# A graph transformer chain on 8 cores: a new static order of every engine's work, and new PSUM banks

## The diff under test

The table of durations that the scheduler works with is replaced: each operation now has two numbers in ns, how long it occupies its engine and when its result can be waited for, with exceptions by stage, and loads have a third, the time on a shared transfer pipe. The scheduler also models that certain operations of VectorE and GpSimd (`SHARED`) do not run beside each other. TensorE may begin at 1.5 us of the model and not at 6.9. The offsets of the ranks are other numbers, now also by operation and stage. The functions that issue the instructions are unchanged; the orders, the banks and the counts of filler matmuls come out differently. The offset lists are left out here.

```diff
-    "SP": {"load": 0.73, "load_adj": 0.37, "load_cols": 0.2, "load_rows": 5.0, "w_load": 0.73, "k_move": 2.0, "store": 1.0},
-    "PE": {"T": 0.43, "k": 1.31, "q": 1.31, "v": 1.31, "S": 0.64, "P": 0.43, "O": 0.29, "o": 1.31, "h": 1.31, "y": 1.31, "qk": 1.31,
-           "S1": 0.43, "P1": 0.22, "u": 1.31, "A": 0.86, "w_mm": 0.86},
-    "ACT": {"T_hi": 0.48, "T_full": 0.48, "k_hi": 0.72, "q_hi": 0.72, "v_hi": 0.48, "v_mid": 0.52, "exp": 1.0, "P_hi": 0.48, "gelu": 0.72,
-            "h_hi": 0.52, "qk_out": 0.7, "exp1": 0.69, "P1_out": 0.26, "u_out": 0.48, "w_hi": 0.52},
-    "DVE": {"bias": 1.33, "edges": 0.73, "stats": 1.15, "apply": 0.65, "T_lo": 0.6, "k_lo": 0.79, "q_lo": 0.79, "v_rest": 0.6, "mask": 0.83,
-            "P_lo": 0.6, "O_out": 0.56, "o_add": 0.7, "y_add": 0.6, "mask1": 0.41, "p_inv": 0.28, "rescale": 0.79,
-            "w_lo": 0.6, "w_col": 0.07, "w_row": 0.34, "widen": 0.39},
-    "POOL": {"consts": 0.85, "zeros": 3.45, "rstd": 0.63, "affine": 2.55, "add_row": 1.23, "v_low": 1.11, "norm": 1.0, "h_lo": 1.23, "w_lo_pool": 1.23},
+    "SP": {"load": (500, 1900), "load_adj": (500, 1900), "load_cols": (500, 1900), "load_rows": (960, 1900), "w_load": (480, 1900),
+           "k_move": (2600, 4800), "store": (500, 2150)},
+    "PE": {"T": (436, 601), "k": (1434, 1599), "q": (1434, 1599), "v": (1434, 1599), "S": (689, 854), "P": (436, 601), "O": (298, 463),
+           "o": (1434, 1599), "h": (1434, 1599), "y": (1434, 1599), "qk": (1434, 1599), "S1": (444, 609), "P1": (218, 383),
+           "u": (1434, 1599), "A": (864, 1029), "w_mm": (888, 1053)},
+    "ACT": {"T_hi": (487, 590), "T_full": (478, 600), "k_hi": (715, 835), "q_hi": (715, 835), "v_hi": (496, 605), "v_mid": (528, 640),
+            "exp": (1000, 1135), "P_hi": (478, 590), "gelu": (715, 830), "h_hi": (524, 630), "qk_out": (760, 840), "exp1": (700, 808),
+            "P1_out": (270, 380), "u_out": (490, 600), "w_hi": (520, 630)},
+    "DVE": {"bias": (1325, 1405), "edges": (1430, 1500), "stats": (1136, 1160), "apply": (643, 725), "T_lo": (600, 685), "k_lo": (786, 868),
+            "q_lo": (786, 868), "v_rest": (602, 680), "mask": (953, 1090), "P_lo": (598, 677), "O_out": (534, 612), "o_add": (790, 870),
+            "y_add": (609, 692), "mask1": (457, 595), "p_inv": (264, 345), "rescale": (792, 870), "w_lo": (600, 682), "w_col": (68, 150),
+            "w_row": (330, 410), "widen": (1530, 1615)},
+    "POOL": {"consts": (850, 980), "zeros": (3440, 3520), "rstd": (790, 740), "affine": (2580, 2640), "add_row": (1230, 1290),
+             "v_low": (1110, 1140), "norm": (1010, 1055), "h_lo": (1230, 1290), "w_lo_pool": (1230, 1290)},
 }
 ENGINE = {name: engine for engine, steps in STEPS.items() for name in steps}
-COST = {name: cost for steps in STEPS.values() for name, cost in steps.items()}
-HOP = {"SP": 2.6, "PE": 0.21, "ACT": 0.1, "DVE": 0.16, "POOL": 0.15}
-OWN_HOP = {"SP": 2.6, "PE": 0.0, "ACT": 0.15, "DVE": 0.13, "POOL": 0.0}
-TABLE_LOAD = 1.3
+STEP = {name: step for steps in STEPS.values() for name, step in steps.items()}
+STEP_IN = {("T_hi", "0"): (722, 825), ("T_hi", "0m"): (722, 825), ("T_lo", "0"): (790, 870), ("T_lo", "0m"): (790, 870),
+           ("qk_out", 4): (490, 600), ("stats", 1): (1860, 1942), ("stats", 2): (1860, 1942), ("stats", 4): (1860, 1942),
+           ("o_add", 0): (600, 680), ("o_add", 3): (600, 680), ("p_inv", 4): (70, 150), ("S1", 4): (888, 1053)}
+MOVED = {"load": 780, "load_adj": 450, "load_cols": 200, "load_rows": 5200, "w_load": 1600}
+HOP = {"SP": 100, "PE": 50, "ACT": 40, "DVE": 40, "POOL": 85}
+SHARED = {"bias": "DVE", "apply": "DVE", "rescale": "DVE", "widen": "DVE", "zeros": "POOL", "affine": "POOL", "add_row": "POOL", "v_low": "POOL",
+          "norm": "POOL", "h_lo": "POOL", "w_lo_pool": "POOL"}
+TABLE_LOAD = 1300
 TABLE = {"exp": "exp", "exp1": "exp", "gelu": "gelu"}
-WARM = 6.9
-SHORT_GAP = 0.6
-FIRST_FILLER, FILLER = 0.43, 0.32
-MADE = 1.4
-SWITCH = 1
-PATIENCE = 0.02
...
-EARLIER = {...}
-EARLIER_IN = {...}
+WARM = 1500
+SHORT_GAP = 600
+FIRST_FILLER, FILLER = 430, 320
+PATIENCE = 20
+EARLIER = {...}
+EARLIER_IN = {...}
+EARLIER_AT = {...}
...
+def step(op):
+    name, s, l, _ = op
+    moved = MOVED.get(name, 0)
+    if name in ("w_load", "w_hi", "w_lo_pool") and JOBS[s][3] == DK:
+        return {"w_load": (480, 1900, 700), "w_hi": (300, 400, 0), "w_lo_pool": (680, 735, 0)}[name]
+    if name == "w_mm" and isinstance(JOBS[s][1], tuple):
+        return 1728, 1893, 0
+    if name == "w_mm" and JOBS[s][0] in ROWED:
+        return 864, 1029, 0
+    return (*STEP_IN.get((name, l), STEP[name]), moved)
+def earlier(op):
+    name, s, l, _ = op
+    if in_stream(op):
+        return EARLIER.get(name, 0) + EARLIER_IN.get((s, l), 0) + EARLIER_AT.get((name, l), 0)
+    return EARLIER.get(name, 0) + EARLIER_IN.get(s, 0) + EARLIER_AT.get((name, s), 0)
 def ordered():
     after = graph()
...
-    cost = {op: COST[op[0]] for op in ops}
+    place = {op: n for n, op in enumerate(ops)}
     engine = {op: ENGINE[op[0]] for op in ops}
-    for op in ops:
-        if op[0] == "w_mm" and isinstance(JOBS[op[1]][1], tuple):
-            cost[op] = 3.5
-        if op[0] == "w_mm" and JOBS[op[1]][0] in ("q0", "k0", "v0"):
-            cost[op] += 0.43
-        if op[0] == "S1" and op[2] == 4:
-            cost[op] *= 2
-        if op[0] == "stats" and op[2] in RESCALED:
-            cost[op] += 0.7
-        if op[0] == "o_add" and op[2] in (0, 3):
-            cost[op] = 0.6
-    def hop(a, b):
-        return (OWN_HOP if engine[a] == engine[b] else HOP)[engine[a]]
+    took = {op: step(op) for op in ops}
     before = {op: [] for op in ops}
     for op, deps in after.items():
         for d in deps:
@@ -304,59 +344,71 @@
     ends = [op for op in ops if not before[op]]
     while ends:
         op = ends.pop()
-        way[op] = cost[op] + max((hop(op, b) + way[b] for b in before[op]), default=0.0)
+        occupied, until, moved = took[op]
+        way[op] = max([occupied] + [until + moved + HOP[engine[b]] + way[b] for b in before[op]])
         for d in after[op]:
             todo[d] -= 1
             if not todo[d]:
                 ends.append(d)
-    rank = {op: way[op] + EARLIER.get(op[0], 0) + EARLIER_IN.get((op[1], op[2]) if in_stream(op) else op[1], 0) for op in ops}
+    rank = {op: way[op] + earlier(op) for op in ops}
     missing = {op: len(deps) for op, deps in after.items()}
     can = [op for op in ops if not missing[op]]
-    free_at, start, end = dict.fromkeys(("SP", "PE", "ACT", "DVE", "POOL"), 0.0), {}, {}
-    bank_free, bank_of, holder = [0.0] * BANKS, {}, {}
+    free_at, start, end = dict.fromkeys(HOP, 0), {}, {}
+    ready = dict.fromkeys(ops, 0)
+    port_free, pipe_free = {"DVE": 0, "POOL": 0}, 0
+    bank_free, bank_of, holder = [0] * BANKS, {}, {}
     free_at["PE"] = WARM
-    table = None
+    table, never = None, 1 << 29
     while can:
         soonest = {}
         for op in can:
-            t = max([free_at[engine[op]]] + [end[d] + hop(d, op) for d in after[op]])
+            t = max(free_at[engine[op]], ready[op])
             if takes_bank(op) and (op[0] != "y" or op[3] == 0):
                 t = max(t, min(bank_free))
             if TABLE.get(op[0], table) != table:
-                t += TABLE_LOAD * SWITCH
+                t += TABLE_LOAD
+            if op[0] in SHARED:
+                t = max(t, port_free["POOL" if SHARED[op[0]] == "DVE" else "DVE"])
             soonest[op] = t
-        lead = min(can, key=lambda op: soonest[op])
+        lead = min(can, key=lambda op: (soonest[op], place[op]))
         limit = soonest[lead] + PATIENCE
-        if limit == float("inf"):
+        if limit >= never:
             raise ValueError("no bank comes free")
-        op = max((o for o in can if engine[o] == engine[lead] and soonest[o] <= limit), key=lambda o: rank[o])
+        op = max((o for o in can if engine[o] == engine[lead] and soonest[o] <= limit), key=lambda o: (rank[o], -place[o]))
         can.remove(op)
-        start[op] = soonest[op]
-        end[op] = free_at[engine[op]] = soonest[op] + cost[op]
+        occupied, until, moved = took[op]
+        t = start[op] = soonest[op]
+        free_at[engine[op]] = t + occupied
+        if op[0] in SHARED:
+            port_free[SHARED[op[0]]] = t + occupied
+        end[op] = t + until
+        if moved:
+            end[op] = pipe_free = max(t + until, pipe_free) + moved
         table = TABLE.get(op[0], table)
         if takes_bank(op):
             if op[0] != "y" or op[3] == 0:
                 n = min(range(BANKS), key=lambda n: bank_free[n])
-                bank_free[n] = float("inf")
+                bank_free[n] = never
                 holder[taker(op)] = n
             bank_of[op] = holder[taker(op)]
         if op in holder:
-            bank_free[holder[op]] = end[op] + HOP[engine[op]]
+            bank_free[holder[op]] = end[op] + HOP["PE"]
         for b in before[op]:
```

(63 more changed lines are left out.)

## The program it belongs to

```python
# x (64, 128, 256), adj (64, 128, 128); layer sizes D = 256, H = 8 heads, FF = 4 * D
# stage 0: pre-norm attention with 8 heads, then an MLP
nx = ln(x, ln1_g, ln1_b)
q, k, v = nx @ wq + bq, nx @ wk + bk, nx @ wv + bv
bias = where(adj > 0, 0.1 * adj * adj, -inf)
x1 = x + softmax(q k^T / sqrt(32) + bias) v @ wo + bo
x = x1 + gelu(ln(x1, ln2_g, ln2_b) @ w1 + b1) @ w2 + b2
# stages 1 and 2: one head, keys of 128 features, twice
for n in range(2):
    q, k = x @ Wq[n].T + bq[n], x @ Wk[n].T + bk[n]
    attn = where(adj == 0, 0, softmax(where(adj == 0, -1e10, q k^T / sqrt(128))))
    x = ln(x + attn x @ Wc[n].T, ln_g[n], ln_b[n])
# stage 3: 8 heads, post-norm;  stage 4: one head of 256 features, post-norm
x = ln(x + softmax(where(adj == 0, -inf, q k^T / sqrt(32))) v @ Wo + bo, gamma, beta)
x = ln(x + softmax(where(adj == 0, -inf, (x @ Wq)(x @ Wk)^T / 16)) (x @ Wv) @ Wo + bo, gamma, beta)
```

## Baseline

| | before |
|---|---|
| device time, median of 3 | 276.62 us |
| span of the profiled execution | 274.4 us (cores: 271.5 to 274.4) |
| TensorE busy | 244.1 us, 89% |
| VectorE busy | 220.4 us, 80% |
| ScalarE busy | 165.1 us, 60% |
| GpSimd busy | 121.5 us, 44% |
| chain that ended last | TensorE 53%, VectorE 33%, issue 6%, ScalarE 4% |

### Its profile

How to read it: one execution, slowest core, us unless ns; L and a number is a source line. 1 busy time by engine, 2 the same in 40 slices (tenths; PEclk the granted TensorE clock), 3 DMA queues, 4 the chain that set the end, 5 groups by cost and what they waited for, 6 DMA issues and landing times.

```text
span 274.4 us, 5731 instructions; the slowest of 8 cores (271.5 to 274.4 us)
## 1 busy us (share of the span) xinstructions
PE 244.1 (89%) x1952; PEld 228.8 (83%) x1952; DVE 220.4 (80%) x771; ACT 165.1 (60%) x423; POOL 121.5 (44%) x113
## 2 busy tenths in 40 slices
PE   7529797998998999999999999999999799899780
PEld 7429687997997999999999999998898699698670
DVE  4697999479949996572559866899999999999865
ACT  1304577168898779565747677664398676824330
POOL 2856666266568413644233430134173221647511
PEclk9958996589999999999999999999999999999996
DMA  5972511536352000000000030011130030000211
GB/s 135 279 219 68 146 33 34 148 85 166 116 155 79 2 0 5 0 2 0 2 0 2 0 81 0 2 38 35 45 76 2 0 79 2 0 2 0 79 39 38
DMA packets 19357, 15.07 MB, mean 55 GB/s; under 512 B 1280, under 2 KB 19200, under 8 KB 19200
## 3 DMA queue, kind: packets, MB, share of 16 engines
q1 hardware_dynamic: 19328, 14.70, 20.3%
HBM read 9.45 MB, written 1.05 MB: 38 GB/s over the span
## 4 chain that ended last, share of the span: by engine, by line
PE 53%; DVE 33%; issue 6%; ACT 4%; DMA 2%; SPq 1%; POOLq 0%; POOL 0%; DVEq 0%
PE bank L670 13%; PE bank L672 12%; PE bank L671 12%; DVE bank L993 6%; PE bank L750 4%; PE bank L777 3%; DVE stats L1050 3%; DVE xn L1062 2%; PE bank L726 2%; DMA adj<-in_adj 2%; DVE x L1132 2%; PE bank L791 2%; DVE p L989 2%; PE bank L857 2%; DVE neg_max L993 2%
## 5 line engine op out<-in xcount | busy, mean ns | idle before, releaser
L993 DVE CUSTOM_DVE_ANT_0 bank<-bank,bias 128x128 f32<-128x128 f32 x152 | 39.2, 319 | 8.1 <-PE bank L840 5.3
L628 POOL TENSOR_TENSOR rstd<-var_eps,minus_half 128x2 f32<-128x2 f32 x24 | 18.8, 785 | 55.9 <-DVE var_eps L1056 55.3
L924 ACT ACTIVATE e<-bank,neg_max 128x128 f32<-128x128 f32 x128 | 36.3, 389 | 9.0 <-DVE neg_max L993 8.9
L648 POOL TENSOR_TENSOR x<-x,rows_all 128x512 f32<-128x512 f32 x16 | 20.5, 1291 | 20.7 <-PE bank L750 16.6
L661 POOL TENSOR_TENSOR hT<-h,hT 128x512 fp32r<-128x512 f32 x16 | 20.7, 1303 | 18.4 <-ACT hT L948 18.1
L670 PE MATMUL bank<-xT,w_w 128*128 128x256 f32 x80 | 23.7, 296 | 0.5 <-DVE xT L989 0.4
L929 ACT ACTIVATE p<-bank 128x512 f16<-128x512 f32 x32 | 19.3, 611 | 5.8 <-PE bank L777 5.7
L670 PE MATMUL bank<-xT,w_k 128*128 128x256 f32 x48 | 14.8, 308 | 8.9 <-DVE xT L1082 8.9
L672 PE MATMUL bank<-xT,w_w 128*128 128x256 f32 x80 | 22.5, 281 | 0.0
L671 PE MATMUL bank<-xT,w_w 128*128 128x256 f32 x80 | 22.5, 281 | 0.0
L989 DVE TENSOR_TENSOR p<-bank,p 128x512 f16<-128x512 f32 x32 | 21.0, 680 | 1.4 <-ACT p L929 1.4
(11 more groups left out here) (133 smaller groups left out, 897.3 us busy)
## 6 DMA issues: line engine op xcount, KB each, us to landing
kD<-kT SPq DMA_DIRECT2D x32, 128.0 KB, 2.8
stage<-in_L_gnn_w SPq DMA_DIRECT2D x8, 256.0 KB, 3.8
rows_all<-in_rows SPq DMA_DIRECT2D x1, 1536.0 KB, 13.1
x<-in_x SPq DMA_DIRECT2D x4, 256.0 KB, 4.6
out<-x SPq DMA_DIRECT2D x4, 256.0 KB, 2.1
adj<-in_adj SPq DMA_DIRECT2D x4, 128.0 KB, 5.0
stage<-in_L_gnn_WcT SPq DMA_DIRECT2D x2, 256.0 KB, 2.9
stage<-in_L_gnn_Wo SPq DMA_DIRECT2D x2, 256.0 KB, 2.8
```

The source lines that it names most:

```text
L628: power = nc.gpsimd.tensor_tensor(rstd[s][:, :], var_eps[s][:, :], minus_half[:, :], ALU.pow)
L648: nc.gpsimd.tensor_tensor(x[s][:, :, :], x[s][:, :, :], row.unsqueeze(1).broadcast_to([P, B, D]), ALU.add).then_inc(row_added.sem, 1)
L924: last = activation(e[:, item(s, l, i) % E_RING, h, :], by_head(u)[:, h], ACT.Exp, scale=-1.0, bias=neg_max[:, b, n:n + 1])
L993: return V.tensor_tensor_reduce(out=scores, in0=scores, in1=mask, op0=ALU.add, op1=ALU.min, scale=-scale, scalar=GREATEST, accum_out=neg)
```

## Expected

The prediction took TensorE to bound the kernel over most of its span, with VectorE the second limit. Its sum was 276.6 - 7 (start) - 2 (end) - 2 (middle) = 265.6 us; it forecast 265.5 us, range 259 to 273 us.

## Timing with the edit

Change in run time: -3.9%.

The new kernel takes 266.38 us (median of 4 runs, 265.26 to 267.0) against 277.15 us before: 10.8 us less, a ratio of 0.9613 with a 95% interval of 0.9569 to 0.9657. The profiled execution has a span of 265.0 us, cores 260.2 to 265.0. In some executions the cores of one die run at a lower clock; a ratio leaves these out, while a median in us is that of all timing runs.

The account below looks back on a forecast made before the run.

Parts of the forecast that it names:

- The hole at the start: First stream's split, behind the second stream's edge bias, leaves TensorE idle 8.06 us; putting it first takes 7 us off.
- TensorE's waits in the middle: Waits of TensorE in the middle of the kernel were to give 2 us more.
- The clock: Granted clock 0.66 from 40 to 60 us; full speed worth some 6 us, but nothing counted.
- The end: Near the end, 2.36 us of fillers and 2.2 us idle in 12; better stagger of last streams takes about 2 us.
- The range's other side: Too-short modelled semaphore waits pile up in full stretches, low clock lasts longer: about 279 us; slower by over 0.5%, chance 0.07.

## Review

### Why the prediction was right, and where its sum was wrong

The forecast was 265.5 us (259 to 273) and the new kernel takes 266.38 us. The total came out nearly right, but its terms did not: the one for the start was much too large, what was won between 30 and 60 us was hardly counted (2 us for all waits in the middle, nothing for the clock), and the two errors cancelled. That the sum met the result is luck.

**The main cause.** Most of what is explained of the gain comes from VectorE work without an early reader that no longer stands where VectorE is full. From 30 to 46 us the kernel before has VectorE full and TensorE not, so what VectorE does first decides how fast TensorE gets on. In the rows below, busy us stand for TensorE, its weight loads, VectorE, ScalarE and GpSimd, in this order; the number behind them is the granted clock.

```profile
30.00:46.00 16.00, 13.04 (x97) 11.71 (x98) 15.86 (x60) 9.57 (x29) 11.80 (x10) 0.93 0.16 49
46.00:60.00 14.00, 14.00 (x82) 13.48 (x82) 8.71 (x32) 5.96 (x14) 5.29 (x5) 0.59 0.44 114
```

The old order put work there that nobody needed soon: edge tables for stage 1, a bias for the fourth stream, a widened bias for stage 3. With four such operations put back into the new order the kernel took 269.46 us, 3.1 us more, and TensorE's lead over the kernel before, after 35 us of its useful work (all matmuls but the fillers, at their full-clock cost), fell from 8.5 to 3.5 us. With eight operations moved in the old order (one split ahead of an edge bias, six pieces of such work later, one memset later) and nothing else, the kernel took 271.85 us, 2.2% less than before, with an interval of 1.5 to 2.9%: about half of the whole gain of 3.9%, at least two fifths and at most three quarters. VectorE's timeline of the kernel before shows the old order in action, an edge table between two halves of probabilities, and TensorE's the wait for the second:

```profile
40.27 0.68 DVE L989 TENSOR_TENSOR p<-bank,p 128x512 f16<-128x512 f32 x1
40.87 1.04 DVE L1039 TENSOR_SCALAR bias<-adj 128x256 f32<-128x256 int32 x1
41.83 0.40 DVE L1040 TENSOR_REDUCE has_edge<-adj 128x2 f32<-128x256 int32 x1
42.27 0.79 DVE L1041 TENSOR_SCALAR has_edge<-has_edge 128x2 f32<-128x2 f32 x1
42.98 0.68 DVE L989 TENSOR_TENSOR p<-bank,p 128x512 f16<-128x512 f32 x1
```

```profile
43.71 0.25 PE L791 MATMUL bank<-v,p 128*128 128x97 bf16 x1 [1.58 <-DVE p L989]
```

The old table of durations held 0.73 us for an edge table; here it took 2.11 us (40.87 to 42.98), and the new table says 1.43 us.

**The hole at the start, 7 us: mis-sized.** The prediction saw TensorE idle for 8.06 us until a VectorE split came, which stood behind an edge bias blocked by a memset, and counted 7 us for it. The mechanism is real, the size is not. With that split alone put first the kernel took 275.39 us, 1.0% less (0.4 to 1.7%). Its lead of 4.8 us after 5 us of useful work shrank to 0.9 us after 15. There the widening of a bias, for which TensorE waits, now took 3.41 us beside GpSimd's second memset, and 1.61 us before; in the kernel with eight moves, where that memset goes later, it took 0.48 us, and 3.4 us of lead were left at the same point. In the new kernel too nothing is left of the early lead by then (35.5 against 35.6 us), as its own start has a 4.11 us wait for a normalisation beside two GpSimd instructions and a 5.41 us wait for the keys' DMA. A hole in a pipeline's first steps is worth only what the next in line, here VectorE beside GpSimd and the key transfer, lets through.

**TensorE's waits in the middle, 2 us: right in kind, missed in place and size.** They were counted for the whole middle. The traces show 8.5 us won before 57 us and nothing net from there to the last stretch: the lead is 8.5 us after 35 us of useful work, 6.7 us after 105 and 8.0 us after 207.

**The clock, counted as nothing: that term was missing.** Before, each of the 8 cores has a second stretch at 1.2 GHz of 6.8 to 13.7 us that begins between 42.2 and 48.5 us, behind TensorE's waits of 38 to 46 us. In the new kernel none has one there, and its granted clock from 40 to 60 us is 1.00, where it was 0.66. From 46 to 60 us TensorE was busy for all of 14.00 us at a clock of 0.59, and VectorE for only 8.71: there the slow clock sets the pace, and no longer VectorE. At half speed 10.2 us, the median length, cost at most 5 us. The Trainium skill, "TensorE: Matmul & The Clock Gate", section "Part 1: The HAM clock gate (the "warmup" mystery)", says that the slow clock is the default state and that activity releases it. On this core the trace agrees, as the clock falls (0.72, then 0.50) in a stretch of 4 us in which TensorE was busy for 2.42 us:

```profile
42.00:46.00 4.00, 2.42 (x19) 2.28 (x18) 3.96 (x11) 2.65 (x7) 2.31 (x2) 0.72 0.00 0
46.00:50.00 4.00, 4.00 (x29) 4.00 (x29) 2.13 (x6) 1.95 (x5) 1.27 (x1) 0.50 0.68 140
```

So the order that keeps TensorE fed may also keep its clock; that the one brings about the other is not shown. With 27 filler matmuls in those waits the clock still fell on seven of the eight cores, on one of them behind 12 us in which TensorE was busy for 11.80. That kernel took 278.71 us, no less than before, but its fillers used 6.51 us of TensorE, twice the waits, so it doesn't say what the clock is worth. The timing runs give a bound. From each core's granted clock and span one can estimate its time at half speed, as twice the missing share of the clock times the span: 26 to 28 us on the median core before, and 11 us after, a difference that is worth at most 8.5 us. The kernel with four operations put back has 10 us and yet takes 3.1 us more than the new one, so those 3.1 us are the order's own. The kernel with eight moves has 22 us, so at most 3 of its 5.8 us of shorter span can be the clock's. How the rest of the gain divides between fewer waits and a faster clock stays open.

**The end, 2 us: right in size, half right in its reason.** From 207 us of useful work on, the seven kernels with the old order there take 22.4 or 22.5 us in the median of their cores, and the three with the new one 20.3 us. The prediction pointed to 12 us near the end, with 2.36 us of fillers and 2.2 us of idle time; those did not change (2.34 and 2.16 us). What changed are TensorE's waits from there to the end, by its timelines before and after:

```profile
255.62 0.66 PE L750 MATMUL bank<-ident,x 128*128 128x128 f32 x4 [0.33 <-POOL x L636]
258.05 0.44 PE L845 MATMUL bank<-ident,e 128*128 128x128 f32 x2 [1.33 <-ACT e L961]
265.72 0.44 PE L845 MATMUL bank<-ident,e 128*128 128x128 f32 x2 [0.65 <-ACT e L961]
266.64 1.13 PE L857 MATMUL bank<-xw,e 128*128 128x256 f32 x4 [0.47 <-ACT e L967]
```

```profile
250.41 0.44 PE L897 MATMUL bank<-ident,e 128*128 128x128 f32 x2 [0.53 <-ACT e L1013]
251.34 0.39 PE L722 MATMUL bank<-xT,w_w 128*128 128x256 f32 x1 [0.50 <-DVE xT L1041]
```

They sum to 2.78 us before and 1.03 us after, 1.75 of the 2.1 us. So the last streams are better staggered, as was expected, though not where it was expected.

**The range's other side** was waits that the new model has too short, piling up to 279 us. They did not. Some of the new plan's assumptions do fail on the chip: it keeps VectorE and GpSimd apart on paper, but at its start a normalisation beside two GpSimd instructions takes 5.13 us.

**Banks.** The change also gives 229 of the 263 results another bank. With the old order and other banks for 187 of them the kernel took 278.32 us, a ratio of 0.9991 (0.9943 to 1.004): other banks alone gain nothing that can be measured.

**What stays open.** Head and rest of the new order do not work alone: with the first 200 operations from the new order and the rest from the old the kernel took 276.87 us, since the work put off came due at once behind the seam (a 3.83 us wait for one split). The eight moves and the new end, added up, make 7.9 of 10.2 us of span (5.8 and 2.1), but they were not run together. The other 2.3 us were not traced to single operations, and are hardly more than two executions of one order differ by.

### What to carry to other kernels

In a stretch where one engine is full and holds up another, look on the full one for work whose reader comes much later, and move it to where that engine has slack, not just a little later: moved into another full stretch, half of the gain was lost again. Judge a hole at the start by what comes next in line, and check a lead at several points of the useful work; a lead made by putting work off is a debt until that work is done. A total that comes out right does not confirm its terms: here a count at the start, in the middle and at the end of both traces showed that little of the start's gain was left. And price a filler by the trace before placing it: 27 of them took twice the time of the waits that they were to fill.

### What the hardware did that was not expected

A VectorE instruction that GpSimd blocks is not always served between two GpSimd instructions. In the new kernel the second half of a normalisation began at 6.29 us and took 4.80 us, where both halves together take 0.73 us elsewhere: it lasted through the end of one GpSimd subtraction (6.07 to 7.50 us) and then through a whole memset (7.44 to 10.95 us).

```profile
6.29 4.80 DVE L1120 TENSOR_SCALAR xn<-x,mean_var,rstd 128x256 f32<-128x256 f32 x1
```

The Trainium skill, "SBUF — State Buffer", section "Who interferes with whom", says that a VectorE instruction in a 2-port mode and a GpSimd instruction hold a shared pair of ports for all of their time, and whoever comes second blocks fully. The trace agrees: 3.42 us for an instruction of 0.28 us beside a memset of 3.52 us before, and 3.41 us against 0.48 us for the widening of a bias, with the second memset beside it and without. Reordering can move such a collision and not remove it: with the split first, the old kernel had TensorE wait for the widening, and the new order has its collision one operation earlier. Only the kernel with the second memset moved was rid of the one at the widening.
